# A Mamba, BitNet, attention and feed-forward chain: last batch scanned by token halves, row work moved to GpSimd and ScalarE

**Profiler page.** How to read it: one execution, slowest core, us unless ns; L and a number is a source line. 1 busy time by engine, 2 the same in 40 slices (tenths; PEclk the granted TensorE clock), 3 DMA queues, 4 the chain that set the end, 5 groups by cost and what they waited for, 6 DMA issues and landing times.

```text
span 317.9 us, 3861 instructions
## 1 busy us (share of the span) xinstructions
PE 245.2 (77%) x1048; PEld 166.8 (52%) x1052; DVE 256.0 (81%) x473; ACT 203.3 (64%) x376; POOL 194.2 (61%) x157
## 2 busy tenths in 40 slices
PE   3886555886569767669789785777988978899896
PEld 3654443563157644337367563433766733587565
DVE  0545999987889888987579999898899968887755
ACT  2699999999486766739158856547852444426170
POOL 0036998895999477995099817949993340220331
PEclk9999776899795999897999979899999999999999
DMA  5949742710102314140003050430200000000001
GB/s 137 339 165 362 284 170 57 231 66 1 66 3 70 132 66 132 37 163 0 0 1 144 24 186 14 136 133 0 69 0 1 33 2 0 0 3 16 0 3 49
DMA packets 9734, 26.21 MB, mean 82 GB/s; under 512 B 2024, under 2 KB 4208, under 8 KB 9072
## 3 DMA queue, kind: packets, MB, share of 16 engines
q1 hardware_dynamic: 9712, 25.96, 23.8%
HBM read 24.78 MB, written 1.18 MB: 82 GB/s over the span
## 4 chain that ended last, share of the span: by engine, by line
PE 35%; DVE 23%; issue 15%; POOL 14%; ACT 7%; DMA 4%; SPq 1%; DVEq 0%; POOLq 0%; ACTq 0%
PE R L700 6%; PE R L607 6%; DVE HP L1000 6%; POOL G L1287 5%; POOL PR L1297 4%; PE Y L480 3%; DVE Z L1010 3%; DMA BS<-bc 3%; PE R L674 3%; PE R L444 2%; PE R L583 2%; DVE XM L1088 2%; PE R L688 2%; ACT SG L818 1%; PE R L597 1%
## 5 line engine op out<-in xcount | busy, mean ns | idle before, releaser
L1287 POOL TENSOR_TENSOR G<-BS,DTU 128x1024 f32<-128x1024 f32 x32 | 75.2, 2369 | 8.9 <-DVE DTU L933 8.9
L1000 DVE TENSOR_TENSOR_SCAN HP<-HP,G 128x1024 f32<-128x1024 f32 x32 | 72.8, 2287 | 3.4 <-ACT HP L772 3.4
L772 ACT ACTIVATE HP<-DT,ANEG 128x255 f32<-128x255 f32 x128 | 53.1, 464 | 0.1
L1297 POOL TENSOR_TENSOR PR<-Z 128x512 f32<-128x512 f32 x32 | 40.8, 1285 | 5.9 <-PE Y L480 3.8
L480 PE MATMUL Y<-PR,EYE 128*128 128x256 f32 x128 | 38.8, 446 | 7.0 <-POOL PR L1297 7.0
L1010 DVE TENSOR_TENSOR Z<-CS,HP 128x1024 f32<-128x1024 f32 x32 | 38.6, 1214 | 0.9 <-POOL PR L1297 0.4
L480 PEld LDWEIGHTS Y<-PR,EYE 128*128 128x128 f32 x128 | 27.5, 224 | 16.7 <-POOL PR L1297 11.7
L674 PE MATMUL R<-WFC,X3T 128*128 128x512 f32 x52 | 27.8, 661 | 10.3 <-ACT HG L866 7.4
L1266 POOL TENSOR_TENSOR RS<-VE,MHALF 128x2 f32<-128x2 f32 (+1 forms) x15 | 10.1, 674 | 40.4 <-DVE VE L1034 36.2
L700 PE MATMUL R<-WPR,HT 128*128 128x256 f32 x112 | 27.4, 401 | 1.3 <-ACT HT L876 0.7
L607 PE MATMUL R<-HAD,XTS 128*128 128x256 f32 x112 | 27.3, 399 | 0.5 <-ACT XTS L825 0.5
(11 more groups left out here) (217 smaller groups left out, 537.7 us busy)
## 6 DMA issues: line engine op xcount, KB each, us to landing
BS<-bc SPq DMA_DIRECT2D x16, 512.0 KB, 4.8
CS<-bc SPq DMA_DIRECT2D x16, 512.0 KB, 4.5
X<-in_x SPq DMA_DIRECT2D x4, 256.0 KB, 5.9
HA<-in_wup SPq DMA_DIRECT2D x1, 1024.0 KB, 8.2
HG<-in_wdown SPq DMA_DIRECT2D x1, 1024.0 KB, 7.8
XM<-in_wgate SPq DMA_DIRECT2D x1, 1024.0 KB, 4.8
WFC<-in_wfc SPq DMA_DIRECT2D x1, 1024.0 KB, 9.8
WPR<-in_wproj SPq DMA_DIRECT2D x1, 1024.0 KB, 7.3
```

Source lines behind the costliest of these rows:

```text
L772: i = act.activation(HP[:, g % 2, n, 1:L], DT[:, b % 2, c, 1:L], ACT.Exp, scale=ANEG[:, c, NQ * q + n:NQ * q + n + 1])
L1000: dve.tensor_tensor_scan(hh, hh, G[:, g % NG, :, :].rearrange("p n l -> p (n l)"), 0.0, ALU.mult, ALU.add).then_inc(s_scan, 1)
L1287: pool.tensor_tensor(G[:, g % NG, :, :], BS[:, n % NBC, :, :], DTU[:, b % 2, c, :].unsqueeze(1).to_broadcast([P, NQ, L]), ALU.mult).then_i ...
L1297: pool.tensor_tensor(PR[:, g % 2, :, :], Z[:, g % NZ, 0:2, :], Z[:, g % NZ, 2:4, :], ALU.add).then_inc(s_pair, 1)
```

**Timings so far.**

| what | value |
|---|---|
| time, median of 3 runs | 318.43 us (318.18 to 322.07) |
| profiled execution, its span | 319.74 us, 317.9 us |
| DVE busy | 256.0 us (81%), 473 instructions |
| PE busy | 245.2 us (77%), 1048 instructions |
| ACT busy | 203.3 us (64%), 376 instructions |
| POOL busy | 194.2 us (61%), 157 instructions |
| chain that ended last | PE 35%, DVE 23%, issue 15%, POOL 14%, ACT 7%, DMA 4% |

**Computes.**

```python
x = x + mamba(ctx, layernorm(x))        # conv, softplus, 16-state scan over 256 tokens, times silu(z)
x = x + bitnet_ffn(layernorm(x))        # int8 rows, ternary weights, silu(gate)*up, Hadamard of 1024, int8, down
x = x + attention(layernorm(x), ctx)    # softmax over ctx scores, which do not depend on x
x = x + ternary_ffn(layernorm(x))       # layernorm, int8 rows, gelu, layernorm, int8 rows

def step(state, inp):                   # the scan of the first layer, per channel and state n
    d, b, c, u = inp
    state = state * exp(d * A) + (d * u) * b
    return state, (state * c).sum(n)
```

**Modification.** Five things are changed, and all six orders are written anew. (1) In the last batch a scan step is 8 states over 128 tokens instead of 4 over 256; the second half's first drive column gets the decayed end state of the first half (`HL`, `DA0`, `CAR`), and the first token half of `Y` is read out after four steps. (2) The first layer norm's pass (`norm1`) is on GpSimd, its quantising pass (`quant_x`) and the softmax normalisation (`sm_norm`) on ScalarE. (3) `quant2` is gone: PE transposes the unrounded `YQ` in float32, ScalarE clips it with a Relu while copying (`copy_q2`), and PE adds a row of correction sums (`DCOL`). (4) Row scalars (variance plus epsilon, `WR`, `GA`, `KK`, `DSC`) are on GpSimd. (5) Small inputs are packed into two transfers, the convolution's loads are issued by ScalarE, batch 0 starts by channel halves (`pieces`), and its first two drives are on VectorE.

```diff
+load_pack, load_ctx0, load_ctx, load_x0, load_weight 0, load_had, load_dtw, load_x, store_bc 0, load_weight 4,
...
+        def split_step(s):
+            return s // 4, s // 2 % 2, s % 2
+        def pieces(b):
+            return [(0, 1), (1, 2)] if b == 0 else [(0, 2)]
...
+            def turn_q2(p, j):
...
+                for c in range(4):
+                    mm = pe.transpose(bank_a(p, i)[:, c * P:(c + 1) * P],
+                                      YQ[:, t, (4 * i + c) * P:(4 * i + c + 1) * P], EYE[:, :])
...
             def down(p, k):
...
+                pe.matmul(bank_a(p, k)[:, 0:D], ONES[0:1, :], DCOL[:, :], start=True, stop=False)
...
+                if b == SPLIT:
+                    t, h, c = split_step(s)
+                    hp = by_tokens(HP[:, g % 2, :, :])
+                    if t:
+                        act.activation(DA0[:, s % 4, :], ANEG[:, c, N2 * h:N2 * (h + 1)], ACT.Exp,
+                                       scale=DT[:, b % 2, c, P:P + 1]).then_inc(s_da0, 1)
+                    act.activation(hp[:, :, 0], ZERO[:, :], ACT.Copy)
+                    for n in range(N2):
+                        i = act.activation(hp[:, n, 1:P], DT[:, b % 2, c, t * P + 1:(t + 1) * P], ACT.Exp,
+                                           scale=ANEG[:, c, N2 * h + n:N2 * h + n + 1])
...
+            def sm_norm(b):
...
+                for t in range(T):
+                    act.activation(EX[:, b % 2, t, :], EX[:, b % 2, t, :], ACT.Identity, bias=NEGD[:, 0:1],
+                                   scale=RINV[:, b, t:t + 1]).then_inc(s_pn, 1)
...
+            def quant_x(p):
...
+                for t in PARTS[p][1]:
+                    act.activation(XN[:, t, :], XN[:, t, :], ACT.Identity, bias=ROUNDC[:, 0:1],
+                                   scale=QS[:, t:t + 1]).then_inc(s_t1, 1)
...
+                act.activation(Q2T[:, t, 4 * i:4 * i + 4, :].rearrange("p c l -> p (c l)"), bank_a(p, i), ACT.Relu,
+                               bias=QTOP[:, 0:1], scale=-1.0).then_inc(s_q2t, 1)
...
             def gate_y(p):
...
-                dve.wait_ge(s_y, ysteps(b + 1))
+                dve.wait_ge(s_y, ysteps(b) + 1 + STEPS // 2 if p == LAST0 else ysteps(b + 1))
...
-            def quant2(p, k):
...
-                dve.tensor_scalar(Q2[:, t, :], YQ[:, t, :], ROUND, QB - 1, ALU.subtract, ALU.min)\
-                    .then_inc(s_q2, 1)
...
             def root(p, i):
...
+                pool.tensor_scalar(VE[:, i, rows], MV[:, i, rows, 1], scale, add, ALU.mult, ALU.add)\
+                    .then_inc(biased, 1)
+                pool.wait_ge(biased, p + 1)
                 pool.tensor_tensor(RS[:, i, rows], VE[:, i, rows], MHALF[:, rows], ALU.pow).then_inc(after, 1)
...
+            def norm1(p):
...
+                for t in ts:
+                    pool.tensor_scalar(XN[:, t, :], X1[:, t, :], MV[:, 0, t, 0:1], RS[:, 0, t:t + 1],
+                                       ALU.subtract, ALU.mult).then_inc(s_xn, 1)
...
             def drive(b, s):
...
+                t, h, c = split_step(s)
+                w = by_tokens(G[:, g % NG, :, :])
+                i = pool.tensor_tensor(w, by_tokens(BS[:, n % NBC, :, :]),
+                                       DTU[:, b % 2, c, t * P:(t + 1) * P].unsqueeze(1).to_broadcast([P, N2, P]),
+                                       ALU.mult)
...
+                    pool.tensor_tensor(CAR[:, s % 4, :], DA0[:, s % 4, :], HL[:, s % 4, :], ALU.mult)\
...
+                    pool.tensor_tensor(w[:, :, 0], w[:, :, 0], CAR[:, s % 4, :], ALU.add).then_inc(s_g, 1)
```

More of the change, by code:

```diff
@@ L92 @@
+gelu 3 1, gelu 4 0, gelu 4 1, copy_h 3 0, copy_h 3 1, copy_h 4 0, copy_h 4 1
 """
 DVE_ORDER = """
[L94 to L102, removed]
@@ L118 @@
-hidden_stats 4 1, hidden_mean 4 0, range4 3 0, rows_out 3 0, range4 4 0, rows_out 4 0
+w_conv, z_stats 0, diag_d, sm_max 0, sm_max 1, sm_inv 0, lost 0, softplus 0, sm_inv 1, a_neg, z_stats 1,
+dt_u 0, drive 0 0, drive 0 1, scan 0 0, read_out 0 0, scan 0 1, scan 0 2, read_out 0 1, read_out 0 2, sm_max 2,
+scan 0 3, read_out 0 3, sm_inv 2, z_stats 2, scan 0 4, read_out 0 4, lost 1, weight_scales 0, weight_scales 1,
+scan 0 5, scan 0 6, read_out 0 5, read_out 0 6, sm_max 3, weight_center 0, scan 0 7, sm_inv 3, softplus 1,
@@ new lines @@
+read_out 0 7, dt_u 1, weight_center 2, gate_y 0, rows_x1 0, scan 1 0, read_out 1 0, range1 0, weight_center 1,
+scan 1 1, read_out 1 1, fix_q1 0, scan 1 2, read_out 1 2, times_up 0 0, times_up 0 1, times_up 0 2,
+times_up 0 3, scan 1 3, read_out 1 3, scan 1 4, read_out 1 4, scales2 0 0, lost 2, scan 1 5, read_out 1 5,
+scan 1 6, softplus 2, read_out 1 6, scales2 0 1, dt_u 2, scan 1 7, read_out 1 7, z_stats 3, scan 2 0,
+rows_x2 0, read_out 2 0, gate_y 1, rows_x3 0, rows_x1 1, range3 0 0, range1 1, range3 0 1, scan 2 1, fix_q1 1,
@@ new lines @@
+read_out 2 1, hidden_stats 0 0, hidden_stats 0 1, hidden_stats 0 2, hidden_mean 0 0, scan 2 2,
+hidden_stats 0 3, hidden_mean 0 1, read_out 2 2, times_up 1 0, times_up 1 1, range4 0 0, times_up 1 2,
+rows_out 0 0, scan 2 3, read_out 2 3, times_up 1 3, scan 2 4, range4 0 1, rows_out 0 1, scales2 1 0,
+read_out 2 4, scan 2 5, read_out 2 5, scales2 1 1, scan 2 6, read_out 2 6, lost 3, scan 2 7, read_out 2 7,
+softplus 3, dt_u 3, rows_x2 1, gate_y 2, rows_x1 2, rows_x3 1, range1 2, range3 1 0, fix_q1 2, range3 1 1,
@@ new lines @@
+weight_round 4, weight_round 2, pair 0 5, pair 0 6, residue 1, weight_round 1, weight_round 0, pair 0 7,
+drive 1 0, drive 1 1, root 0 0, norm1 0, drive 1 2, drive 1 3, pair 1 0, scales1 0, drive 1 4, pair 1 1,
+drive 1 5, pair 1 2, stages 0 0, stages 0 1, pair 1 3, one_plus 2, pair 1 4, drive 1 6, residue 2, root_z 2,
+down_scale 0 0, pair 1 5, drive 1 7, pair 1 6, drive 2 0, drive 2 1, down_scale 0 1, pair 1 7, root 0 1,
+centre3 0 0, centre3 0 1, root 0 2, root 1 0, norm1 1, drive 2 2, scales1 1, pair 2 0, pair 2 1, root4 0 0,
@@ new lines @@
+centre4 0 0, drive 2 3, root_z 3, stages 1 0, root4 0 1, drive 2 4, mean_z 2, mean_z 3, pair 2 2, centre4 0 1,
+pair 2 3, stages 1 1, drive 2 5, drive 2 6, drive 2 7, pair 2 4, pair 2 5, one_plus 3, pair 2 6,
+down_scale 1 0, down_scale 1 1, residue 3, pair 2 7, root 1 1, root 2 0, norm1 2, centre3 1 0, centre3 1 1,
+root 1 2, drive 3 0, scales1 2, drive 3 1, drive 3 2, stages 2 0, pair 3 0, drive 3 3, stages 2 1, pair 3 1,
+centre4 1 0, root4 1 0, centre4 1 1, pair 3 2, root4 1 1, drive 3 4, pair 3 3, down_scale 2 0, drive 3 5,
@@ L135 @@
+drive 3 6, down_scale 2 1, pair 3 4, pair 3 5, drive 3 7, pair 3 6, root 2 1, root 3 0, norm1 3, centre3 2 0,
+root 2 2, pair 3 7, root 4 0, norm1 4, scales1 3, centre3 2 1, scales1 4, root4 2 0, centre4 2 0,
+down_scale 3 0, down_scale 4 0, centre4 2 1, root4 2 1, root 3 1, root 4 1, centre3 3 0, centre3 4 0, root 3 2,
+root 4 2, centre4 3 0, root4 3 0, root4 4 0, centre4 4 0
 """
 SP_ORDER = """
-load_ctx 0, load_qk, load_ctx 1, load_conv, load_ctx 2, load_x 1, load_weight 1, load_small, load_eye,
@@ L165, in sem @@
             return ctx.enter_context(nc.semaphore(name))
[L167 removed]
+        BCD = [nc.dram_tensor(f"bc{i}", (2 * NST, L), F32, kind="Internal").ap() for i in range(SPLIT)]
+        BCS = nc.dram_tensor("bcs", (T, 2 * NST, P), F32, kind="Internal").ap()
         X = sb("X", [P, B, T, D])
         CT = sb("CT", [P, B, TAPS - 1 + L])
[L171 removed]
+        PACK = sb("PACK", [P, NPACK])
+        INW = PACK[:, 0:D]
+        VEC = PACK[:, D:D + 3 * T].rearrange("p (i t) -> p i t", i=3)
+        XPW = PACK[:, D + 6:D + 6 + T * XR].rearrange("p (t r) -> p t r", t=T)
+        ALOG = PACK[:, D + 86:D + 86 + T * NST].rearrange("p (t n) -> p t n", t=T)
+        BQK = PACK[:, NPACK - 2:NPACK]
+        EYEQK = sb("EYEQK", [P, 3, P])
+        EYE = EYEQK[:, 0, :]
+        WQK = EYEQK[:, 1:3, :]
         WCONV = sb("WCONV", [P, TAPS, D])
[L173 removed]
         DTW = sb("DTW", [XR, D])
[L175 to L176 removed]
         AEXP = sb("AEXP", [P, T, NST])
         ANEG = sb("ANEG", [P, T, NST])
[L179 to L182 removed]
         DIAGD = sb("DIAGD", [P, T, P])
@@ L297, in bank_m @@
             return R[2][:, :]
-        d_ctx = [sem(f"d_ctx{b}") for b in range(B)]
-        d_x = [sem(f"d_x{b}") for b in range(B)]
-        d_in, d_cw, d_xp, d_dtw, d_vec, d_alog = (sem(n) for n in (
-            "d_in", "d_cw", "d_xp", "d_dtw", "d_vec", "d_alog"))
-        d_qk, d_eye, d_had = (sem(n) for n in ("d_qk", "d_eye", "d_had"))
+        d_ctx0, d_ctx = sem("d_ctx0"), sem("d_ctx")
+        d_x0, d_x = sem("d_x0"), sem("d_x")
+        d_pack, d_dtw, d_eyeqk, d_had = (sem(n) for n in ("d_pack", "d_dtw", "d_eyeqk", "d_had"))
+        d_cw = [sem(f"d_cw{i}") for i in range(2)]
         d_w = [sem(f"d_w{i}") for i in range(5)]
@@ L351, in jobs, with by_tokens, wait_ctx, wait_x @@
             return [(2 * k + i, t, i) for k, t in enumerate(PARTS[p][1]) for i in range(2)]
+        def by_tokens(w):
+            return w.rearrange("p n (k l) -> p (n k) l", k=2)
+        def split_step(s):
```

(192 more changed lines are left out.)

542 lines of the change are left out of this document (269 added, 273 removed).

**After the run.** New time over old: 1.0774, so slower.

The changed kernel takes 344.19 us (median of 4 runs, 341.92 to 345.18) against 318.31 us before: 1.0774 times as long, 95% interval 1.0677 to 1.0871. It is slower by 26 us.

The account below looks back on a forecast made before the run. VectorE was taken as the busiest engine, setting the pace while the scans run. From 318.4 us, 12 over the scans, 6 at the start and 3 at the end were subtracted, giving 297 us, range 284 to 311.

Parts of the forecast that it names:

- GpSimd about 15 us more: Load taken up by GpSimd from VectorE's moved passes and row scalars: about 15 us more, an estimate.
- Each GpSimd scalar queued behind a drive holds VectorE up, giving 322 us: Strongest opposing case: eight waits per batch, each of one 2.4 us drive, take back the whole 21 us and more.
- About 41 us less: VectorE's relief from the re-quantising pass, normalising passes and about 80 row scalars leaving: about 41 us.
- 37 net of what is added: VectorE's 41 us less, against 4 us for two drives and the carry copies.
- The some 80 scalars: About 80 row scalars of some 0.3 us each leave VectorE, most for GpSimd.
- I count only 12 us of the 37 as gained over the scans: Over the scans: four engines then about equally loaded, so only 12 of 37 us gained.
- 6 at the start: Kernel start: packed inputs, convolution first and a start by channel half gain 6 us.
- 3 at the end: Kernel end: half scan begins the first half only about two steps early, each GpSimd scalar adds a handover; 3 us gained.
- not by 16: Load taken up by ScalarE: about 16 us more, 6 of them the last batch's shorter decays.
- The shorter decays: Last batch's decays on ScalarE in twice as many, shorter instructions: 6 us more if half of their 0.46 us is overhead.
- the 8 that were counted: Load added to PE for float32 transposes and corrections: about 8 us, an estimate.

**Why the prediction was wrong.**

**The main cause of the slowdown is one word in GpSimd's instructions: `subtract`.** The change removed small VectorE instructions that negated a mean and let GpSimd subtract the mean itself. In that form a pass over 1024 columns takes 3.71 us instead of 1.17, one over 256 columns 1.14 to 1.22 us instead of 0.48 to 0.55. There are 24 such passes; with them written without subtract GpSimd is busy 30.1 us less. Four of the long ones fall after the last scan, where VectorE waits for each, 17.3 us in all. With the same passes written with multiply and add only, on the same engine in the same order, the changed kernel took 320.55 us instead of 344.19; and the kernel before took 329.95 us instead of 319.44 with nothing but subtract put into two of its passes. Both directions show it.

The Trainium skill, GPSIMD Engine Reference, section 4.1 (Engine selection), says that one-input elementwise work on GpSimd runs roughly at line rate. The forms without subtract fit it: 1.12 to 1.17 us for 1024 columns, against an estimate of 0.85 us for one column per cycle of the 1.2 GHz that the page gives. The subtract form, 3.71 us, does not; the measurement decides.

**"GpSimd about 15 us more"** is the step that failed. It was 46.9 us more (194.2 to 241.1). Once subtract was gone it was 16.8 us more (211.0), near the 15, so the amount of moved work was right and the price of one operation was not. The prediction names no other price for a normalising pass than VectorE's row (3.0 us for the eight), and no cost for the two passes that stayed on GpSimd with `subtract` in place of `add`, the mean removals ahead of the fourth layer's two quantisations (`D3`, `HD`): these alone grew from 13.2 to 38.8 us.

**"Each GpSimd scalar queued behind a drive holds VectorE up, giving 322 us"**, the counter-story, named the right engine and the wrong reason. A scalar costs 0.19 to 0.27 us. With 54 of them back on VectorE the changed kernel still took 340.38 us; and with subtract gone, putting them back cost 6.5 us (327.04 against 320.55). Its sum does not come out either: eight waits of 2.4 us in each of four batches are 77 us, and 322 us stands for 25.

**"About 41 us less" for VectorE, 37 net of what is added**, was mis-sized too: VectorE fell by 20.7 us (256.0 to 235.3), and by 20.9 without subtract. The passes that left are as counted, 17 us in the rows of the kernel before. The some 80 scalars make 17 us there, not 24, and neighbouring rows overlap (VectorE's rows add up to 278 us, its busy time is 256), so that taking one out frees less than its row. Two drives on VectorE took 4.5 us. And three two-input passes of the first layer that the change left on VectorE, `RES`, `DT` and `DTU`, went from 8.2 to 12.6 us without subtract: every execution of theirs that took much longer than before ran beside GpSimd instructions. In the kernel before no execution of `RES` or `DTU` did.

**"I count only 12 us of the 37 as gained over the scans", 6 at the start, 3 at the end**: without subtract the sum of 21 us should have appeared, but 320.55 us is no gain. The missing 23.5 us against the forecast of 297 are a second error, and this is what can be said of it, from the stretches of the kernel before and then of the changed kernel without subtract (length, then PE, PEld, DVE, ACT, POOL busy, granted clock, DMA share, GB/s):

```profile
0.00:31.10 31.10, 21.09 (x80) 15.33 (x81) 11.64 (x37) 22.10 (x47) 7.87 (x15) 0.99 0.72 248
31.10:252.00 220.90, 166.92 (x703) 112.66 (x705) 196.13 (x300) 156.12 (x293) 170.56 (x122) 0.91 0.24 81
252.00:318.00 66.00, 57.18 (x268) 38.78 (x267) 48.19 (x138) 25.08 (x38) 15.76 (x22) 0.99 0.03 9
```

```profile
0.00:31.10 31.10, 17.72 (x62) 12.61 (x63) 12.09 (x34) 19.99 (x44) 5.01 (x10) 0.95 0.72 259
31.10:252.00 220.90, 176.49 (x777) 120.93 (x775) 183.94 (x243) 174.26 (x355) 186.82 (x182) 0.91 0.24 80
252.00:318.00 66.00, 57.08 (x270) 39.09 (x270) 39.08 (x92) 31.74 (x46) 19.20 (x44) 1.00 0.03 9
```

- *Scans.* First scan start to last scan end is 222.0 us before (31.09 to 253.07) and 220.9 after (31.12 to 252.05). In that stretch VectorE has 12 us less, but ScalarE 18, GpSimd 16 and PE 10 us more. VectorE waits longer instead: for ScalarE's activation of the gate 17.7 us over the whole execution, where it was 9.5. Over the whole execution ScalarE grew by 22.7 us (203.3 to 226.0), not by 16; the prediction has no term for the five more table loads of 1.28 us (34 instead of 29), which are 6.4 us of it. The shorter decays cost 5.9 us more (53.1 to 59.0), as it had counted.
- *Start.* The 6 us were 0. The prediction read the first drive as ending at 29 us, but its row gives only the drive's part of the chain; the drive ran from 27.75 to 30.09, and the first scan waited for ScalarE's decays, done at 31.06 us. Without subtract the convolution's output came 3.5 us sooner (12.43 against 15.90), but ScalarE then ran a 1.90 us weight pass and a Relu ahead of the exponential, and its first decays were done at 29.80 us, only 1.3 us sooner. That little was lost again to the two drives that VectorE made ahead of its first scan: the first took 3.37 us and the second ended at 31.20 us.
- *End.* The half scan by itself earned 4.3 us (324.82 without it), more than the 3 counted. Yet the stretch from 252 us on is as long as before, with PE at 57 of 66 us in both: part of a batch came earlier, but PE had as much left to do.

Undone one at a time in the kernel without subtract, three parts each proved a gain, together 18.8 us: with the scalars back on VectorE it took 327.04 us (6.5 more), with the normalising passes back there 328.53 (8.0 more), with the last batch scanned whole 324.82 (4.3 more). Since the kernel without subtract is no faster than the one before, the remaining parts must have cost about as much, or some of each gain is only that an undone part sits in orders not written for it. The 8.0 are in part such a case: two of the eight first-layer passes put back took 2.43 us each beside a GpSimd drive, where they had taken 0.41. The float32 transposes and the correction matmuls add 9.5 us to PE (the transposes go from 4.9 to 8.8 us, the corrections are 5.6), near the 8 that were counted. Which of them, the start or the new orders took the gain back was not tried and stays open.

**What to carry to other kernels.**

When a change swaps an operation on an engine and not only the place of the work, look for a row with that very operation on that engine; a row of the same shape with another operation is no price. On GpSimd here, `x - m` as multiply by -1 and add `m` was three times as fast over 1024 columns and more than twice over 256, and an absolute maximum does not notice the sign. Relief of one engine need not shorten anything: 12 us off VectorE beside 44 us added on three engines changed the length of the scans by 1 us.

**What was not expected of the hardware.**

- The scalar instruction of GpSimd with subtract first: 3.71 to 3.76 us for 1024 columns and 1.14 to 1.22 for 256, against 1.12 to 1.17 and 0.48 to 0.55 with add. Its tensor-tensor instruction shows no such gap: over 512 columns the adds of the Hadamard stages (`XM` from `HA`) took 1.270 us and the subtracts 1.269.
- VectorE's first drive took 3.37 us beside a GpSimd drive and the second 1.21 us after it. Tile `G` in the kernel after (count, shortest/median/longest ns, first and last start us), and GpSimd's timeline at that time (start us, us):

```profile
L1069 DVE TENSOR_TENSOR G<-BS,DTU x2: 1210/2289/3368, 27.3 to 30.6; 128x1024 f32<-128x1024 f32 x2
```

```profile
27.14 2.46 POOL L1441 TENSOR_TENSOR G<-BS,DTU 128x1024 f32<-128x1024 f32 x1 [2.74 <-DVE DTU L1062]
```

  The Trainium skill, Advanced Engine Details and Errata, section GPSIMD Details, says that GpSimd shares a read and a write interface with VectorE and that VectorE instructions in a 2-port mode or with two SBUF inputs conflict with it. By that rule, the trace agrees: both drives read two SBUF tiles, and only the one that overlapped was slow.
- A one-input pass on VectorE was slow beside a GpSimd drive, too: the same normalising pass took 0.407 us on average in the kernel before, with no GpSimd instruction beside it, and 0.933 us when it was put back into the changed kernel. There two of eight executions took 2.43 us each: they began 0.07 and 0.20 us into a GpSimd drive and ended 0.15 us after it. The other six took 0.40 to 0.58 us. Not every overlap costs: one of these six began first, ran into the start of a drive and took 0.41 us. Whether the pass ran in a 2-port mode, no run shows.
